# A routed mixture of experts behind masked attention: where the tail's sums are held, copied and mixed

**Trace summary.** How to read it: one execution, slowest core, us unless ns; L and a number is a source line. 1 busy time by engine, 2 the same in 40 slices (tenths; PEclk the granted TensorE clock), 3 DMA queues, 4 the chain that set the end, 5 groups by cost and what they waited for, 6 DMA issues and landing times.

```text
span 611.7 us, 18099 instructions
## 1 busy us (share of the span) xinstructions
PE 553.6 (90%) x6827; PEld 434.3 (71%) x6827; DVE 491.0 (80%) x1137; ACT 428.0 (70%) x744; POOL 204.7 (33%) x187
## 2 busy tenths in 40 slices
PE   2567699999999999899999999999999989888884
PEld 1455477777777777787887877888788768766652
DVE  6999577798688888767978897989778978877777
ACT  2477588767777777677777767777778777746753
POOL 5776200020011067100300774603007764601741
PEclk9978799999999999999999999999999999989999
DMA  9900458876533466544453565453545642223352
GB/s 279 281 1 2 151 172 253 244 233 226 191 139 138 147 243 226 181 158 170 147 174 130 202 200 203 136 192 129 191 140 184 209 175 59 79 70 85 88 148 69
DMA packets 67236, 98.59 MB, mean 161 GB/s; under 512 B 4152, under 2 KB 48976, under 8 KB 67152
## 3 DMA queue, kind: packets, MB, share of 16 engines
q1 hardware_dynamic: 62752, 89.92, 44.7%
q0 software_dynamic: 3584, 7.35, 3.9%
q10 hardware_dynamic: 816, 0.16, 0.1%
HBM read 80.63 MB, written 16.78 MB: 159 GB/s over the span
## 4 chain that ended last, share of the span: by engine, by line
PE 64%; issue 10%; DVE 10%; POOL 6%; DVEq 4%; ACT 3%; DMA 2%; ACTq 1%
PE ps_o L831 8%; PE ps_o L836 8%; PE ps_s L768 7%; PE ps_o L834 7%; PE ps_s L772 7%; PE ps_s L771 7%; PE ps_s L773 7%; POOL xs_rows L560 4%; PE ps_y L885 1%; PE ps_z L866 1%; PE ps_y L884 1%; PE ps_t L847 1%; DVE e_l L1349 1%; PE ps_y L886 1%; PE ps_z L868 1%
## 5 line engine op out<-in xcount | busy, mean ns | idle before, releaser
L645 ACT ACTIVATE e_f<-ps_s 128x512 f32<-128x512 f32 x256 | 152.3, 597 | 99.2 <-PE ps_s L773 96.4
L1134 DVE TENSOR_TENSOR e_l<-e_f,e_h 128x1024 bf16<-128x1024 f32 x128 | 159.5, 1246 | 64.1 <-ACT e_h L647 58.2
L831 PE MATMUL ps_o<-xa,e_h 128*128 128x129 f16 x1024 | 180.7, 221 | 0.3
L836 PE MATMUL ps_o<-xa,e_l 128*128 128x129 f16 x1024 | 180.9, 221 | 0.0
L834 PE MATMUL ps_o<-xl,e_h 128*128 128x128 bf16 x1024 | 180.6, 220 | 0.0
L647 ACT ACTIVATE e_h<-e_f 128x1024 f16<-128x1024 f32 x128 | 135.3, 1057 | 4.0
L831 PEld LDWEIGHTS ps_o<-xa,e_h 128*128 128x128 f16 x1024 | 100.0, 98 | 8.0 <-issue 1.7
L834 PEld LDWEIGHTS ps_o<-xl,e_h 128*128 128x128 f16 x1024 | 100.5, 98 | 6.3
L768 PE MATMUL ps_s<-mask_i,noedge 128*128 128x128 bf16 x1024 | 99.9, 221 | 2.7 <-ACT kqh L621 2.4
L560 POOL DMA_INDIRECT xs_rows<-w_in,idx x56 | 65.1, 1163 | 109.3 <-issue 109.3
L836 PEld LDWEIGHTS ps_o<-xa,e_l 128*128 128x128 bf16 x1024 | 100.0, 98 | 0.0
(11 more groups left out here) (208 smaller groups left out, 1036.6 us busy)
## 6 DMA issues: line engine op xcount, KB each, us to landing
adj_in<-in_adj_dram SPq DMA_DIRECT2D x32, 2048.0 KB, 9.0
xs_rows<-xs SPq DMA_DIRECT2D x18, 256.0 KB, 8.8
xs<-xs_rows SPq DMA_DIRECT2D x18, 256.0 KB
ys_rows<-w_in SPq DMA_DIRECT2D x18, 256.0 KB, 2.4
base<-in_x_dram SPq DMA_DIRECT2D x4, 512.0 KB, 6.9
w_in<-in_L_ffn_W_dram SPq DMA_DIRECT2D x4, 512.0 KB, 13.0
out_dram<-base SPq DMA_DIRECT2D x8, 256.0 KB
xs_rows<-w_in,idx POOLq DMA_INDIRECT x56
```

Of the source, the lines that this page charges most:

```text
L645: A.activation(e_f[:, n % 2, b * CH:(b + 1) * CH], ps_s[:, v % 3, :], ACT.Exp, scale=SC).then_inc(e_ok, 1)
L831: M.matmul(ps_o[:, s, 0:D + 1], e_h[:, u, w], tile(xa, j), start=(j == 0 and s % 2 == 0), stop=False, skip_group_check=True)
L836: mm = M.matmul(ps_o[:, s, 0:D + 1], e_l[:, u, w], tile(xa, j), start=False, stop=True, skip_group_check=True)
L1134: V.tensor_tensor(e_l[:, u], e_f[:, n % 2], e_h[:, u], ALU.subtract).then_inc(el_ok, 1)
```

**Old kernel.**

| what | before |
|---|---|
| median of three runs | 613.46 us |
| the profiled execution, its own time | 613.49 us |
| its span in the trace | 611.7 us |
| TensorE busy | 553.6 us (90%) |
| VectorE busy | 491.0 us (80%) |
| ScalarE busy | 428.0 us (70%) |
| GpSimd busy | 204.7 us (33%) |
| mean granted TensorE clock | 0.98 |
| 570 to 580 us: PE, DVE, ACT busy | 9.24, 7.20, 7.80 us |
| 590 to 600 us: PE, DVE, ACT busy | 8.31, 8.98, 6.56 us |

**Reference program.**

```python
# x: [4096, 128]; adj: [4096, 4096] int32; 8 experts, 128 -> 256 -> 128
def _L0_gnn_ref(features, adj, Wq, Wk):
    Qn = _cos_normalize(features @ Wq.T)
    Kn = _cos_normalize(features @ Wk.T)
    att = softmax(jnp.where(adj > 0, Kn @ Qn.T, NEG), axis=1)
    prop_fea = att @ features
    adj_mask = (jnp.sum(adj, axis=1) > 0).astype(features.dtype)[:, None]
    prop_fea = adj_mask * prop_fea + (1.0 - adj_mask) * features
    return 0.5 * prop_fea + 0.5 * features

def _L0_ffn_ref(x, Wg, bg, bias, W1, b1, W2, b2):
    topk_vals, topk_idx = jax.lax.top_k(x @ Wg + bg + bias, 2)
    topk_w = softmax(topk_vals, axis=-1)
    combine = (one_hot(topk_idx, 8) * topk_w[..., None]).sum(axis=1)
    h = relu(einsum('td,edh->teh', x, W1) + b1)
    y = einsum('teh,ehd->ted', h, W2) + b2
    return einsum('ted,te->td', y, combine)

x = x + _L0_gnn_ref(_layernorm(x), adj, Wq, Wk)
x = x + _L0_ffn_ref(_layernorm(x), Wg, bg, bias, W1, b1, W2, b2)
```

**Modification.** Odd pieces that are projected wholly between steps 128 and 137 (that is one, j = 17) sum in the bank `y_of[0]` and not in `ps_y`; TensorE waits before a piece for the copying out of the last piece in the same bank. Two hidden tiles of one step are placed side by side (`SLOT`), and cast and subtracted in one instruction each, over 512 columns, once both are there. In the tail the pieces are copied out by ScalarE, ahead of that step's `dense_relu`, and no longer by VectorE behind that step's `dense_low`. The mixes v = 8 to 13 stand at steps 140, 142, 144, 146, 149 and 151.

```diff
@@ -100,6 +100,7 @@
     STEPS = ready
     N_MAIN = sum(len(v) for n, v in at_step.items() if n < C * S)
     END = DENSE_0 + HALVES + 1
+    MIX_AT = [DENSE_0 + k for k in (3, 5, 7, 9, 12, 14)]
     assert STEPS + 2 + LAG < END
 
     def tiles(n):
@@ -107,6 +108,17 @@
         return at_step.get(n, [])
 
     STEP_OF = {m: n for n, ms in at_step.items() for m in ms}
+    SLOT, SLOTS = {}, 0
+    for n in sorted(at_step):
+        if len(at_step[n]) == 2 and SLOTS % 2:
+            SLOTS += 1
+        for m in at_step[n]:
+            SLOT[m] = SLOTS
+            SLOTS += 1
+
+    def last_in_slot(m, size):
+
+        return max((i for i in range(m) if SLOT[i] % size == SLOT[m] % size), default=None)
 
     def turned_at(n):
 
@@ -117,6 +129,11 @@
     def projected(n):
 
         return [m for m in range(M_T) if STEP_OF[m] + (LAG if C * S - 1 <= STEP_OF[m] < DOUBLE_0 else 1) == n]
+
+    def apart(j):
+
+        ns = [n for n in range(STEPS + LAG) for m in projected(n) if PIECE_OF[m] == j]
+        return j % 2 == 1 and ns[0] > C * S and ns[-1] < DENSE_0
 
     def half_at(n):
 
@@ -370,6 +387,17 @@
                 skip_runtime_bounds_check_because="the table is clamped where it is written")
             return dict(zip(ms, values))
 
+        APART = [apart(j) for j in range(N_P)]
+        assert any(APART)
+
+        def y_bank(j):
+
+            return y_of[0] if APART[j] else ps_y[:]
+
+        def before_in_bank(j):
+
+            return max((i for i in range(j) if APART[i] == APART[j]), default=None)
+
         def z_of(m):
 
             n = STEP_OF[m]
@@ -661,10 +689,10 @@
                     own.update(load_owners(mybir.EngineType.Activation, owner, BATCH_OF[m], E_N - 1))
                 e = own[m]
                 act.wait_ge(z_ps, tiles(STEP_OF[m])[-1] + 1)
-                if m >= 2:
-                    act.wait_ge(hl_ok, m - 1)
+                if last_in_slot(m, 2) is not None:
+                    act.wait_ge(hl_ok, last_in_slot(m, 2) + 1)
                 for f in range(FB):
-                    mm = A.activation(h_f[:, m % 2, f * P:(f + 1) * P], z[:, f * P:(f + 1) * P], ACT.Relu,
+                    mm = A.activation(h_f[:, SLOT[m] % 2, f * P:(f + 1) * P], z[:, f * P:(f + 1) * P], ACT.Relu,
                                       scale=1.0 / W_SCALE, bias=b1c[:, f * E_N:(f + 1) * E_N][:, bass.ds(e, 1)])
                 mm.then_inc(h_ok, 1)
 
@@ -713,6 +741,14 @@
                     hidden(m, z_of(m))
                 for m in turned_at(n):
                     turned_rows(m)
+            def evict(j):
+
+                g, k, n = PIECE_AT[j]
+                act.wait_ge(y_ps, FIRST_TILE[g] + k + n)
+                if j >= 2:
+                    act.wait_ge(ys_out[j % 2], 16 * (j // 2))
+                A.activation(y_s[:, j % 2, 0:n, :], y_bank(j)[:, 0:n, :], ACT.Copy).then_inc(y_ev, 1)
+
             def dense_relu(p):
 
                 e, f = divmod(p, FB)
@@ -738,6 +774,8 @@
                     if m in FIRST_TILE:
                         act.wait_ge(idx_ok, FIRST_TILE.index(m) + 1)
                     hidden(m, z_of(m))
+                for j in evicted_at(n - 1):
+                    evict(j)
                 if half_at(n) is not None:
                     dense_relu(half_at(n))
                 for m in turned_at(n):
@@ -871,19 +909,19 @@
             def project(m, e):
 
                 j, k = PIECE_OF[m], m - PIECE_OF.index(PIECE_OF[m])
-                if k == 0:
-                    pe.wait_ge(y_ev, j)
+                if k == 0 and before_in_bank(j) is not None:
+                    pe.wait_ge(y_ev, before_in_bank(j) + 1)
                 pe.wait_ge(hl_ok, m + 1)
-                o = ps_y[:, k, :]
+                o = y_bank(j)[:, k, :]
                 M.matmul(o, ones3[:], b2_p[:].rearrange("p a d -> p (a d)")[:, bass.ds(e, P)],
                          start=True, stop=False, skip_group_check=True)
                 for f in range(FB):
                     d = slice(f * E_N * D, (f + 1) * E_N * D)
                     wh, wl = w2h[:, d][:, bass.ds(e, D)], w2l[:, d][:, bass.ds(e, D)]
                     w = slice(f * P, (f + 1) * P)
-                    M.matmul(o, h_h[:, m % 4, w], wh, start=False, stop=False, skip_group_check=True)
-                    M.matmul(o, h_h[:, m % 4, w], wl, start=False, stop=False, skip_group_check=True)
-                    mm = M.matmul(o, h_l[:, m % 4, w], wh, start=False, stop=(f == FB - 1),
+                    M.matmul(o, h_h[:, SLOT[m] % 4, w], wh, start=False, stop=False, skip_group_check=True)
+                    M.matmul(o, h_h[:, SLOT[m] % 4, w], wl, start=False, stop=False, skip_group_check=True)
+                    mm = M.matmul(o, h_l[:, SLOT[m] % 4, w], wh, start=False, stop=(f == FB - 1),
                                   skip_group_check=True)
                 mm.then_inc(y_ps, 1)
 
@@ -907,6 +945,8 @@
                 v = e % 2
                 y = y_of[v]
                 if f == 0:
+                    if e == 0:
+                        pe.wait_ge(y_ev, max(j for j in range(N_P) if APART[j]) + 1)
                     if e == 1:
                         pe.wait_ge(g_rd, C)
                     if e >= 2:
@@ -1133,14 +1173,16 @@
                     dve.wait_ge(pv, n - ER + 1)
                 V.tensor_tensor(e_l[:, u], e_f[:, n % 2], e_h[:, u], ALU.subtract).then_inc(el_ok, 1)
 
-            def hidden(m):
-
-                dve.wait_ge(h_ok, m + 1)
-                if m >= 4:
-                    dve.wait_ge(y_ps, m - 3)
-                V.tensor_copy(h_h[:, m % 4], h_f[:, m % 2])
-                dve.drain()
-                V.tensor_tensor(h_l[:, m % 4], h_f[:, m % 2], h_h[:, m % 4], ALU.subtract).then_inc(hl_ok, 1)
+            def hidden(ms):
+
+                k, u = SLOT[ms[0]] % 4, SLOT[ms[0]] % 2
+                h, f = slice(k, k + len(ms)), slice(u, u + len(ms))
+                dve.wait_ge(h_ok, ms[-1] + 1)
+                if last_in_slot(ms[-1], 4) is not None:
+                    dve.wait_ge(y_ps, last_in_slot(ms[-1], 4) + 1)
+                V.tensor_copy(h_h[:, h], h_f[:, f])
+                dve.drain()
+                V.tensor_tensor(h_l[:, h], h_f[:, f], h_h[:, h], ALU.subtract).then_inc(hl_ok, len(ms))
 
             def evict(j):
 
@@ -1148,7 +1190,7 @@
                 dve.wait_ge(y_ps, FIRST_TILE[g] + k + n)
                 if j >= 2:
                     dve.wait_ge(ys_out[j % 2], 16 * (j // 2))
-                V.tensor_copy(y_s[:, j % 2, 0:n, :], ps_y[:, 0:n, :]).then_inc(y_ev, 1)
+                V.tensor_copy(y_s[:, j % 2, 0:n, :], y_bank(j)[:, 0:n, :]).then_inc(y_ev, 1)
 
             def mix(v):
 
@@ -1401,8 +1443,8 @@
                     finish(c)
                 if n < C * S - 2:
                     low(n + 2)
-                for m in tiles(n):
-                    hidden(m)
+                if tiles(n):
+                    hidden(tiles(n))
                 if c == 0 and 3 <= p < 3 + PIECES:
                     weights_low(p - 3)
                 if c == 0 and LOW_B2 <= p < LOW_B2 + 3:
@@ -1422,17 +1464,15 @@
                     rank_gate(LAST)
                 if n == GATE_7 + 3:
                     weigh(LAST)
-                for m in tiles(n):
-                    hidden(m)
+                if tiles(n):
+                    hidden(tiles(n))
                 if half_at(n) is not None:
                     dense_low(half_at(n))
-                for j in evicted_at(n - 1):
-                    evict(j)
                 p = half_at(n - 2)
                 if p is not None and p % FB == FB - 1:
                     dense_mix(p // FB)
                 for v in range(V_TAIL, V_ALL):
-                    if n == DENSE_0 + 6 + 2 * (v - V_TAIL):
+                    if n == MIX_AT[v - V_TAIL]:
                         mix(v)
             dve.drain().then_inc(done, 1)
 # ---- launch: one core; inputs and outputs as the reference has them ----
```

**After the run.** About level: a run takes 0.44% less time than it did.

The changed kernel took 609.89 us (median of 12 runs, 608.48 to 612.04), the kernel before on the same chips 613.45 us (12 runs, 610.50 to 614.98). The measured ratio of the two is 0.9956, 95% interval 0.9938 to 0.9973: 2.7 us less (1.7 to 3.8). The two medians by themselves are 3.6 us apart; the text goes by the ratio, which has an interval.

A forecast was written before the change was run, and what follows sets the result against it. VectorE was taken to set the pace from 586 us to the end, a path through TensorE, ScalarE and VectorE from 565 to 586; 1.6 + 0.3 + 1.0 + 0.5 - 0.4 = 3.0 us less, 610.4 us, range 608.4 to 612.4.

The forecast's parts named there:

- Copies: Tail, 565 to 586 us: copying out on ScalarE about 2 us sooner gains 0.35 us in each of three pairs, 1.0 in all.
- The 0.4 us for the last piece: At the last piece ScalarE must first wait for its sums, with the dense activation behind it: 0.4 us lost.
- The last routed mix off the end: Chain's last stretch: the mix of v = 13 leaves its place before the last dense mix, which starts near 606.1: 1.6 us less.
- idle time of VectorE: Mixes of v = 8 and 9 were to fall into steps where VectorE waits, 1.99 us idle at 585.91.
- One pair of steps without a mix: Further on from the mixes of v = 8 and 9, one pair of steps has no mix: another 0.3 us gained.
- Casts by twos: Casting hidden tiles in pairs relieves VectorE only where it has idle time: 0 us.
- A second bank for piece 17: Steps 133 to 137: piece 17 needs no free bank, 0.5 us gained.
- The other side, 615.0 us: ScalarE's copies delay every dense activation over 1 us, four times; last gather holds up v = 13's mix; slower overall given 0.07.

**Why the prediction was right in its total and wrong in most of its terms.**

The forecast was 610.4 us, 3.0 us less; measured were 609.89 us and 2.7 us less (1.7 to 3.8). The main cause, by the traces, is that the copies of the tail's sums left VectorE's queue and are made by ScalarE ahead of its dense activation. Alone, that change made the kernel 1.9 us faster (0.5 to 3.3), and shortened the stretch from the first dense activation to the end from 47.58 to 45.25 us, at least as much as the whole change did (45.67); with all of the change but this the stretch took 46.74 us. The forecast had put the larger half on the mixes. The timed runs agree that the copies alone give something, but don't rank the parts: all but the copies' move was 3.9 us faster than before (2.5 to 5.2), where the stretches that can tell account for 1.5 us.

- Copies, said to give 0.35 us in each of three pairs of steps, 1.0 in all, because ScalarE would have no room for more, and to lose 0.4 us at the last piece. The size was wrong. Before, TensorE stood 0.93, 0.76 and 1.02 us for a copy that stood in VectorE's queue; the second of these copies could have been made 2 us sooner. With the copies moved alone, the stretch from the first to the seventh dense activation fell by 2.25 us (20.41 to 18.16), not 1.0: 0.23, 0.68 and 1.25 us around the three places. The last two waits were gone. At the first place TensorE stood 0.92 us as before, now with nothing that the profile shows, so that the forecast's size was about right for that one alone. ScalarE did have room: the forecast took a single wait of 1.05 us for all that it idled, but in the 25 us around these steps it was busy for 17.4 us before and for 20.5 with the copies alone, and its idle time before was all spent waiting for products of TensorE. The 0.4 us for the last piece weren't lost: ScalarE did wait 0.95 us for its sums, yet the seventh dense activation began 2.68 us after the sixth, 3.93 before. The Trainium skill, page "PSUM — Partial Sum Buffer", section "Engine vs sequencer instructions", says that the queues of ScalarE and VectorE are strictly first in, first out; the traces agree: the second copy began at 573.62 us, behind casts and subtractions that had occupied VectorE since 571.26, though the last product that it needed had started at 571.25.
- The last routed mix off the end, said to give 1.6 us: right where it was looked for. The last dense mix began 1.84 us after the last subtraction, 3.41 before. But the mixes were said to fall into idle time of VectorE, and this step failed. Moved forward, the first one stood ahead of a cast that TensorE then awaited for 1.58 us (0.17 us with the mixes put back), and the next three stood at steps that hold a dense mix too. With the mixes put back and all else kept, the kernel took 1.60 us more at the end and 1.36 us less ahead of it, so that moving them gave 0.24 us net, and no loss showed in time (ratio 0.9945 to before, against 0.9956). With the mixes' places changed alone it took 1.35 us less (0.25 to 2.45) than before. So gains don't add here: the copies' move shortened the dense stretch by 2.33 us alone and by 1.07 beside the rest, and the mixes' places give something without it, beside it hardly anything (0.07 us with single casts, 0.24 with casts by twos). That both take time out of VectorE's queue would explain it; this is argued, not shown.
- One pair of steps without a mix, said to give 0.3 us: in the changed kernel the pair without one (between the subtractions of the half experts 10 and 12) took 3.66 us, against about 4.0 with one, so that is there; but pairs with mix and dense mix in one step took up to 4.36 us, and the stretch from the seventh dense activation to the last subtraction grew by 0.24 us.
- Casts by twos, said to give 0: about right in sum, but for two terms that cancel. The last chunk of attention took 0.6 us less in all four kernels that had them (66.0 against 66.6 to 66.7), and the dense stretch 0.49 us more (0.66 with the mixes late). A subtraction over a pair's 512 columns took 693 ns, over 256 columns 425 ns, so a pair saves 157 ns in one. The Trainium skill, page "VectorE: DVE Perf Modes", section "The TRN2 errata — SBUF-src ops pay a fixed extra latency per instruction", gives (N + 151) / 0.96 ns for an fp32 addition of two tensors with N columns; taken over to these subtractions that is an estimate of 691 and 424 ns, and the traces agree.
- A second bank for piece 17, said to give 0.5 us: nothing that the traces show. Without it the stretch from the last attention sums to the first dense activation took 26.59 us, with it 26.61, and the kernel without it was as fast within the intervals (ratio 0.9961 to before).

That the total came out is luck in good part: a term taken too small (1.0 less 0.4 for the copies, which gave 2.3 us) and terms taken too large (1.9 for the mixes, where 0.24 was left, 0.5 for the bank) offset each other, the casts by twos cost 0.5 to 0.7 us in the dense stretch, and the last chunk of attention gave 0.6 us, neither of which was in the sum. The other side, 615.0 us by ScalarE's copies holding up each dense activation and a late gather, did not come: the last gather was issued at 593.63 us, and the mix that reads it began at 599.38 with no wait for it.

What stays open: how much the mixes' places give without the copies moved, since that kernel's trace had a fall of the clock in the stretch in question. With all of the change but the copies' move the dense stretch was 0.84 us shorter than before, and casts by twos cost 0.5 to 0.7 us of it elsewhere, so 1.3 to 1.5 us is an estimate for the mixes' places; it fits the 1.35 us less (0.25 to 2.45) that they gave alone in time. Open too is why the kernels with single casts (5.0 us less than before) and with the copies on VectorE (3.9) came out faster in time than their traces' stretches say. And the copies changed both engine and place in the order of work: a copy by VectorE placed ahead of its casts and dense subtraction was not run, so no run shows that it takes ScalarE to win this.

**What to carry to other kernels.**

Before moving work off the end of a saturated queue, look at what the new place stands ahead of: idle time that is itself a wait for a product is not free if the work delays the next input of that product. A short copy that frees a buffer belongs where nothing stands ahead of it when the sums are ready, here on the other engine's queue and not behind VectorE's casts and subtractions; find it by the wait of the producer, not by the busy share of the copier, and expect that a wait put down to the copy may hide a second one as long. And when parts of a change relieve the same queue, run each alone and all but each, as their gains may not add; where single times scatter by more than the parts are worth, compare stretches of the traces between the same instructions, and look at the clock in them.

**What the runs showed of the hardware.**

The granted clock of TensorE falls at different places from one execution to the next. In the first chunk, where no kernel has a changed instruction, the granted clock from 20 to 123 us was 0.95 in two of the eight traces, whose first chunk took 120.34 and 120.72 us, and 0.90 to 0.92 in four, whose first chunk took 121.64 to 122.97 us. Between the traces before and after (0.92 and 0.95) the first chunk differed by 2.25 us, and everything behind it stood that much later. Between 535 and 560 us a fall stood in six of the eight traces, at different places (one window of five microseconds at 0.66, at 540 us before and at 550 us after), and in two there was none. A fall in the dense part ahead of 600 us was seen in one run of eight. TensorE had been busy for 4.05 of the 5 us ahead of it; it cost about 2 us. The timeline of TensorE in that run, the mixes' places alone:

```profile
583.29 0.63 PE L901 MATMUL ps_s<-kqh,w1h 128*128 128x512 f16 x1
583.72 0.63 PE L902 MATMUL ps_s<-kql,w1h 128*128 128x512 bf16 x1
584.15 0.63 PE L903 MATMUL ps_s<-kqh,w1l 128*128 128x512 f16 x1
```

Its starts lie 0.43 us apart, where they lie 0.22 apart at the full clock. The cost is an estimate from the time between the sixth and the eighth dense activation: 7.71 us in that run, 5.64 before, and 5.44 in the kernel with all of the change but the copies' move, which has its mixes at the same steps and the full clock there.
